# A two-layer graph attention kernel: other slots for the first iteration's low parts, W2 folding and x parts, and a second projection split at its last head

### Which function is being tuned?

```python
def gat_layer(x, mask, W, a_src, a_dst, bias, concat):
    xl = (x @ W).reshape(B, N, H, F)
    asrc = jnp.einsum('bnhf,hf->bnh', xl, a_src)
    adst = jnp.einsum('bnhf,hf->bnh', xl, a_dst)
    e = jax.nn.leaky_relu(asrc[:, :, None, :] + adst[:, None, :, :], 0.2)
    e = jnp.where(mask[..., None], e, -1e9)
    attn = jax.nn.softmax(e, axis=1)
    out = jnp.einsum('bsdh,bshf->bdhf', attn, xl)
    ...
    return out + bias
mask = (adj > 0) | jnp.eye(N, dtype=bool)[None]
h = jax.nn.elu(gat_layer(x, mask, W1, att_src1, att_dst1, b1, concat=True))
h = gat_layer(h, mask, W2, att_src2, att_dst2, b2, concat=False)
x = _layernorm(x + h)
```

### What was edited?

Four constants that pin work of the first iterations to slots are changed. The low parts of head 2 (`low_part_first`, q = 2) go from one batch in slot 3 to one in each of slots 1 to 8, those of head 3 from one batch in slot 6 to one in each of eight slots from 8 to 19. The attention columns of W2 (`fold2`) go from slots 24 to 31 to slots 13 to 20. Four x tiles of graph 2, which iteration 0 splits in parts, go from slots 33 to 39 to slots 22 to 30. ScalarE's copy of the projection of graph 1, which overwrites what the low parts read, waits for each low part instead of for all. `project2` is cut in the first three heads, which wait for the ELU of head 2 alone, and the last head, which waits for that of head 3; in the last iteration this is done for pairs of blocks.

```diff
--- before.py
+++ after.py
@@ -57,15 +57,16 @@
     L_PROJ1_SPREAD = (1, 3, 6, 9, 12, 14, 17, 20)
     L_PARTS_FIRST = (1, 5, 7, 9, 10, 12, 13, 15)
     L_PARTS_AHEAD = (33, 35, 37, 39)
+    L_PARTS_SECOND = (22, 25, 28, 30)
     L_PARTS = (8, 10, 13, 16)
     L_CHAIN1 = 21
     L_GROW1 = 28
-    L_FOLD2 = 3 * T
+    L_FOLD2 = T + 5
     L_PARAMETERS = S1 + 3
     L_FIRST_BOUNDS = T + 1
     L_NORMS1 = tuple(range(T + 5, 3 * T + 5, 2))
     L_BOUNDS1 = S1 - 3
-    L_FIRST_LOW = (None, None, 3, 6)
+    L_FIRST_LOW = (None, None, tuple(range(1, T + 1)), tuple(L - 1 for L in L_PROJ1))
     L_CHAIN2 = 0
     L_GROW2 = 8
     L_JUDGE = S1
@@ -341,8 +342,9 @@
                     parts.append((1, L_PARTS_FIRST.index(L)))
                 if 1 <= i < B - 1 and L in L_PARTS:
                     parts.append((i + 1, XR + L_PARTS.index(L)))
-                if 0 <= i < B - 2 and L in L_PARTS_AHEAD:
-                    parts.append((i + 2, L_PARTS_AHEAD.index(L)))
+                ahead = L_PARTS_AHEAD if i >= 1 else L_PARTS_SECOND
+                if 0 <= i < B - 2 and L in ahead:
+                    parts.append((i + 2, ahead.index(L)))
                 return parts
 
             def turned(b, n):
@@ -661,11 +663,17 @@
                         pe.wait_ge(z_ready, i * GROUPS + m // GB)
                     nc.tensor.transpose(htr_ps[:, (m % GB) * P:(m % GB + 1) * P], z0[:, m % 4, :], ident[:]).then_inc(htr_done, 1)
 
-                def project2(i, n):
+                def project2_heads(i, n, heads):
+                    for c in heads:
+                        last = nc.tensor.matmul(proj2_bank(i, n)[:, 0:V2W], hT[:, c, n * P:(n + 1) * P], w2[:, c, :],
+                                                start=(c == 0), stop=(c == FC - 1))
+                    return last
+
+                def project2_first_heads(i, n):
                     if split and n == 0 and first(i, 1):
                         pe.wait_ge(w2_ready, 1)
                     if n % GB == 0:
-                        pe.wait_ge(hT_ready, i * GROUPS + ((H - 1) * T + n) // GB + 1)
+                        pe.wait_ge(hT_ready, i * GROUPS + ((H - 2) * T + n) // GB + 1)
                     if n >= 2:
                         pe.wait_ge(v2_raw, i * T + n - 1)
                     elif has(i)[2] and n == 1 and not split:
@@ -674,10 +682,12 @@
                         pe.wait_ge(v1_raw, (i + 2) * T)
                     else:
                         pe.wait_ge(v2_raw, i * T)
-                    for c in range(FC):
-                        last = nc.tensor.matmul(proj2_bank(i, n)[:, 0:V2W], hT[:, c, n * P:(n + 1) * P], w2[:, c, :],
-                                                start=(c == 0), stop=(c == FC - 1))
-                    last.then_inc(proj2_done, 1)
+                    project2_heads(i, n, range(FC - 1))
+
+                def project2_last_head(i, n):
+                    if n % GB == 0:
+                        pe.wait_ge(hT_ready, i * GROUPS + ((H - 1) * T + n) // GB + 1)
+                    project2_heads(i, n, (FC - 1,)).then_inc(proj2_done, 1)
 
                 def turn_amax1(i):
                     pe.wait_ge(amax_ready, i + 2)
@@ -811,8 +821,13 @@
                             if l1 and L == htr_slot[m]:
                                 transpose_h(i, m)
                         if l1 and L >= S1:
-                            for n in proj2_blocks(i, L):
-                                project2(i, n)
+                            blocks = proj2_blocks(i, L)
+                            for n in blocks[0::2]:
+                                two = blocks[n - blocks[0]:n - blocks[0] + 2]
+                                for m in two:
+                                    project2_first_heads(i, m)
+                                for m in two:
+                                    project2_last_head(i, m)
                         if ends(i) and L == L_CHAIN2_LAST - 1:
                             turn_amax2(B)
                         if ends(i) and L == L_CHAIN2_LAST:
@@ -888,8 +903,8 @@
                     src_a, src_b = proj1_banks(i, n)
                     if n == 0 and not first(i, 0):
                         act.wait_ge(v1_ready, b * T)
-                        if split and first(b, 2):
-                            act.wait_ge(first_lo, (H - 1) * T)
+                    if split and first(b, 2) and not first(b, 1):
+                        act.wait_ge(first_lo, (H - 2) * T + n + 1)
                     nc.scalar.mul(raw1[:, n, 0:HF // 2], src_a[:, 0:HF // 2], unit1 * VSCALE)
                     nc.scalar.mul(ab[:, n, :], src_a[:, HF // 2:WA], unit1)
                     nc.scalar.mul(raw1[:, n, HF // 2:HF], src_b[:, 0:HF // 2], unit1 * VSCALE).then_inc(v1_raw, 1)
@@ -1440,9 +1455,10 @@
                         if split and first(i, 0) and L == SLOTS:
                             for n in range(T):
                                 low_part_first(n, 1)
-                        if split and first(i, 1) and l1 and L in L_FIRST_LOW:
-                            for n in range(T):
-                                low_part_first(n, L_FIRST_LOW.index(L))
+                        if split and first(i, 1) and l1:
+                            for q in range(2, H):
+                                if L in L_FIRST_LOW[q]:
+                                    low_part_first(L_FIRST_LOW[q].index(L), q)
                         if split and first(i, 1) and l1 and L == L_FIRST_BOUNDS:
                             dve.wait_ge(norms1_ready, T)
                             take_bounds(bounds1_taken, 1, 0, 0)
```

### Where does the old version spend its time?

One profiled execution on the slowest core, in us unless ns is written; L12 is line 12 of the kernel. 1 busy time (PEld: TensorE's weight loads), 2 busy tenths in 40 slices (PEclk: granted clock), 3 DMA queues, 4 the chain that ended last, 5 costly groups with the idle time before them and its releaser, 6 DMA issues.

```text
span 844.1 us, 24474 instructions
## 1 busy us (share of the span) xinstructions
PE 790.2 (94%) x9337; PEld 722.9 (86%) x9337; DVE 713.3 (85%) x1587; ACT 545.0 (65%) x1666; POOL 162.6 (19%) x235
## 2 busy tenths in 40 slices
PE   7769978999999999999999999999999999999895
PEld 6669967998899988998899988899889988989784
DVE  4797788798988989799888989889887988996395
ACT  4756684777758676776858676676857767554231
POOL 0000000001620046000630126100540016211231
PEclk9779999999999999999999999999999999999998
DMA  8229232335234342454224352453332341330011
GB/s 270 99 58 186 76 98 64 90 127 171 70 108 135 100 144 72 120 145 145 82 91 101 114 176 75 119 160 105 104 105 74 121 164 57 96 102 2 14 38 55
DMA packets 75470, 89.27 MB, mean 106 GB/s; under 512 B 35984, under 2 KB 62288, under 8 KB 75344
## 3 DMA queue, kind: packets, MB, share of 16 engines
q1 hardware_dynamic: 75344, 87.62, 34.7%
HBM read 71.70 MB, written 8.55 MB: 95 GB/s over the span
## 4 chain that ended last, share of the span: by engine, by line
PE 57%; DVE 26%; issue 6%; ACT 4%; POOL 4%; DMA 2%; SPq 0%; POOLq 0%; DVEq 0%; ACTq 0%
PE acc L716 11%; PE acc L718 11%; PE pair_ps L678 11%; PE acc L717 11%; DVE p L1143 7%; PE pair_ps L654 7%; DVE p L1152 6%; DVE v L1362 2%; PE htr_ps L662 2%; DVE hT L1165 2%; DMA y<-in_x_dram 2%; POOL rstd L1071 1%; PE acc L654 1%; POOL rstd L1069 1%; DVE v L1352 1%
## 5 line engine op out<-in xcount | busy, mean ns | idle before, releaser
L716 PE MATMUL acc<-v,p 128*128 128x129 f16 (+1 forms) x2528 | 499.3, 232 | 9.5 <-DVE v L1352 3.4
L718 PE MATMUL acc<-v,p 128*128 128x129 f16 (+1 forms) x2528 | 498.9, 231 | 0.0
L717 PE MATMUL acc<-v,p 128*128 128x129 f16 (+1 forms) x2528 | 498.6, 231 | 0.0
L1143 DVE SCALAR_TENSOR_TENSOR p<-G,ug,mask 128x1024 f32<-128x1024 f32 x248 | 317.3, 1280 | 1.9 <-DMA G<-g_rows 1.9
L716 PEld LDWEIGHTS acc<-v,p 128*128 128x128 f16 x2528 | 250.5, 99 | 19.6 <-DVE v L1352 5.4
L717 PEld LDWEIGHTS acc<-v,p 128*128 128x128 f16 x2528 | 249.4, 99 | 14.0
L718 PEld LDWEIGHTS acc<-v,p 128*128 128x128 f16 x2528 | 247.7, 98 | 6.6
L678 PE MATMUL pair_ps<-w,hT 128*128 128x258 f32 x512 | 123.0, 386 | 9.6 <-DVE hT L1165 7.8
L837 ACT ACTIVATE z<-acc,rden 128x128 f32<-128x128 f32 x256 | 89.2, 368 | 48.3 <-DVE rden L1157 46.7
L1078 POOL TENSOR_TENSOR y<-y,bias 128x256 f32<-128x256 f32 x48 | 42.7, 894 | 390.7 <-DMA y<-in_x_dram 390.2
L678 PEld LDWEIGHTS pair_ps<-w,hT 128*128 128x128 f32 x512 | 94.0, 192 | 24.6 <-DVE hT L1165 9.9
(11 more groups left out here) (171 smaller groups left out, 962.9 us busy)
## 6 DMA issues: line engine op xcount, KB each, us to landing
adj<-in_adj_dram SPq DMA_DIRECT2D x64, 512.0 KB, 4.9
G<-g_rows SPq DMA_DIRECT2D x38, 512.0 KB, 4.1
x_t<-in_x_dram SPq DMA_DIRECT2D x64, 128.0 KB, 3.9
y<-in_x_dram SPq DMA_DIRECT2D x48, 128.0 KB, 4.2
out_dram<-y SPq DMA_DIRECT2D x48, 128.0 KB, 1.7
raw<-in_x_dram SPq DMA_DIRECT2D x16, 128.0 KB, 3.5
out_dram<-raw SPq DMA_DIRECT2D x16, 128.0 KB, 1.8
xT<-x_parts SPq DMA_TRANSPOSE x56, 2.5
```

The lines of the kernel that those rows point to most:

```text
L716: nc.tensor.matmul(dst, p_hi, v_lo, start=(s == 0), stop=False)
L717: nc.tensor.matmul(dst, p_hi, v_hi, start=False, stop=False)
L718: return nc.tensor.matmul(dst, p_lo, v_hi, start=False, stop=(s == T - 1))
L1143: nc.vector.scalar_tensor_tensor(out=p[:, (par + u) % 2, s, :], in0=pair_ps[:] if in_psum else G1[:, u % 2, :], scalar=ug1[:, par, 0, s * ...
```

### How fast was the old version?

| what | before |
|---|---|
| time, median of 3 runs | 844.67 us (840.13 to 845.95) |
| the profiled execution: time, span | 846.24 us, 844.1 us |
| TensorE (PE) busy | 790.2 us, 94% of the span |
| VectorE (DVE) busy | 713.3 us, 85% |
| ScalarE (ACT) busy | 545.0 us, 65% |
| the chain that ended last | PE 57%, DVE 26%, issue 6%, ACT 4% |
| mean of one: weight tile p on DVE (L1143) | 1280 ns |
| mean of one: square of a projected block on ACT (L990) | 383 ns |

### What was expected?

VectorE was taken to set the pace in two first-iteration stretches, TensorE to bound the stages of six projection waits. Gains 2.4 + 1.7 + 2.5 + 1.8 = 8.4 us, taken as 8: 836.7 us, range 831.5 to 842.

### Did it help?

Change in run time: -1.1%.

The changed kernel takes 834.93 us (median of 6 runs, 833.51 to 837.61); the kernel before took 844.92 us in its 6 runs. The ratio is 0.9887, 95% interval 0.9871 to 0.9903: 1.1% faster, 10 us. The forecast was 836.7 us.

A forecast was written before the change was run, and what follows sets the result against it.

The forecast's parts named there:

- Low parts: First iteration before the second head: nine low parts fewer on VectorE, where TensorE waits, gain 2.4 us.
- nine parts at 0.27 us, and VectorE sets the pace: Before the second head: VectorE busy 16.50 of 16.50 us; seven low parts instead of sixteen come first, 2.4 us off.
- x parts: Before the second iteration: four x parts of 0.41 us each leave VectorE, with some ScalarE work; counted as 1.7 us gain.
- the DMAs that transpose the split tiles: In SyncE's queue just ahead of the G rows' loads; holding the rows up 3 us was part of the 846 us case.
- The six passes in the middle: Second projection's six other waits share 2.8 us in TensorE-bound stages; three heads ahead of the wait gain 2.5 us.
- The last pass: Twelve of 32 instructions run inside the 2.81 us wait, worth at most 2.8 us; less bank waits, 1.8 us gain.
- Pairs of blocks fill both PSUM banks: Last iteration: the third block waits for a square and a copy, some 0.38 us each; about 0.5 us lost, twice.
- The first pass's projection: First iteration's second projection: its 2.21 us of waiting lie where VectorE sets the pace, and gain nothing.
- The folding: W2 folding moved to slots where TensorE is full and VectorE has room: should cost little.

### Why was the prediction right, and which of its terms were not?

The forecast was 836.7 us, with a sum of 8.4 us of gain cut to 8; the kernel gained 10 us, from 844.92 to 834.93 us. The direction and the main places were right. The main cause is the second projection cut at its last head: with all four heads of the projection put behind the wait again, and nothing else changed, the kernel took 839.74 us, 4.8 us more. Held against the kernel before, which was timed beside each of them, its ratio is 0.9934 and the changed kernel's 0.9887, which makes 4.0 us ("by the ratios" below), give or take 2. (The traces would make it 6.9 us from the start of pass 1 to the last projected block, 4.3 in the middle passes and 2.6 in the last, but that execution took 842.91 us, the slowest of its four; the place is shown, the exact size is not.) The second cause is the low parts taken off VectorE in the first head: with the two batches alone put back it took 837.94 us, 3.0 us more (2.5 us by the ratios). The folding of W2 and the x parts, moved to other slots, together bring nothing that the timed runs resolve.

- **Low parts, forecast 2.4 us, measured 3.0 us.** The step "nine parts at 0.27 us, and VectorE sets the pace" held: in the trace 3.1 us came back by block 16 with the batches, most of it those nine parts. The step counted only VectorE. TensorE waits longer with the batches, and its granted clock was then 0.79 in the 8 us after the first head, with the single parts 1.00; whether this is the rest of the 3.1 us no run separates. The Trainium skill ("TensorE: Matmul & The Clock Gate", Part 1) says that the default is the throttled state and activity lifts it, with 1.2 and 2.4 GHz as the two states; the windows agree, 0.50 and 1.00 being those levels and the values between being mixes within a window.
- **x parts, forecast 1.7 us, measured nothing.** Putting them back alone gave 834.44 us against 834.93 us. The forecast had taken four splits of x tiles off VectorE ahead of the second pass, which is right (1.35 us by the traces). It had also named the DMAs that transpose the split tiles and now stand ahead of the G rows (a small store and then a load, for which the first weight tile waits), but charged them almost nothing. In this pair of traces that tile came 1.79 us later with the parts early: the store and load took 8.8 us from the store's issue to the tile, against 7.7 us with the parts late, with the DMA share at 1.03 and 0.17 while the store was under way, and the store itself was issued 0.69 us later. In six traces with early parts the 8.8 us range from 8.0 to 10.3 us, so the direction is shown and the size is not.
- **The six passes in the middle, forecast 2.5 us, 4.3 us in the traces.** The mechanism, three heads run ahead of the wait for the last head's ELU, was right; the size was read from the wrong number. In pass 1 the wait is written as 0.47 us, but from the start of the transposition before it to the first matmul of the projection it was 0.74 us, and is 0.11 us; with 0.10 us of shorter matmuls that is 0.73 us in the pass looked at; the six passes gave 4.27 us together. With the projection whole again 4.32 us came back in the same passes.
- **The last pass, forecast 1.8 us, 2.4 us in the traces up to the last projected block.** Pairs of blocks fill both PSUM banks, and the third block waits for one: this was named, at 0.5 us in each of two groups, and cost TensorE 0.67 us in each (two matmuls start 0.79 and 0.32 us after the one before, where they otherwise follow at 0.22 us); ScalarE's two copies in a row add 0.4 us at the end. What outweighs this is the clock, which the forecast left out: before, it was 0.50 and 0.77 in the 4.2 us behind the wait, a loss of about 2.20 x 0.50 + 2.00 x 0.23 = 1.6 us. With the waiting time filled by matmuls that are thrown away, and all 32 instructions still behind the wait, the clock stayed at 1.00. With the whole projection put back the clock was 0.76 and 0.50 there again. The pairing itself was not needed: with single blocks the kernel took 834.62 us.
- **The first pass's projection, forecast as no gain.** Its wait of 2.21 us lies where VectorE sets the pace, so the forecast gave it nothing. This stays open. The start of pass 1 moves by up to 1.9 us between two executions of the same instructions, so the 1.9 us by which it moved with the projection whole again can't be put down to the projection. A low clock may be part of it: in that trace it was 0.66 in the 4 us around the end of the 2.20 us wait, where the kernel before had 1.00.
- **The folding, forecast at little.** Alone put back it gave 835.60 us, 0.7 us more (0.9 us less by the ratios), with 1.42 us lost in its old slots in the trace; no gain of it is shown in the time.

The parts put back one at a time give 4.8 + 3.0 + 0.7 - 0.5 = 8.0 us of the 10 us by the medians, and only 4.0 + 2.5 - 0.9 - 1.5 = 4.1 us of 9.5 us by the ratios. The rest lies in the scatter of these runs and in what the parts share, and was not told apart. That the forecast came so near is in part luck, since its errors had opposite signs: 1.7 us too much for the x parts, and about 3 us too little for the rest (0.6 us for the low parts, 1.8 us in the middle passes, 0.6 us in the last).

### What carries over to other kernels?

Look for work that needs only a part of what a wait guards and run that part ahead: here three of four heads, in each of eight passes, for the price of one more wait. Count a short TensorE wait from the start of the matmul before it and not by the idle time alone, and read the granted clock behind it: where it has fallen, add what the next matmuls lose. Before moving small DMAs, look at what else must land in the new place: a store and load that stand in a chain can lose what the engine gains.

### What was not expected of the hardware?

The length of one idle time of TensorE did not tell what the granted clock did. In the last pass it fell to 0.50 after 2.81 us and stayed at 1.00 after 1.51 us. In the first pass of the kernel before it stayed at 1.00 after 2.21 us (the first row below, from just before that wait's end), and with the projection whole again it was 0.66 after 2.20 us at the same place (the second row). At the end of the first pass of the changed kernel it fell after two idle times of 1.90 us with three matmuls between them (the last two rows):

```profile
123.00:127.00 4.00, 3.79 (x17) 3.33 (x18) 4.00 (x9) 4.00 (x17) 0.00 (x0) 1.00 0.18 37
123.00:127.00 4.00, 3.74 (x11) 3.06 (x12) 4.00 (x9) 2.85 (x12) 0.00 (x0) 0.66 0.02 4
...
128.00:131.50 3.50, 0.34 (x3) 0.17 (x3) 3.50 (x12) 0.00 (x0) 0.00 (x0) 1.00 0.00 1
131.50:135.00 3.50, 3.45 (x30) 3.32 (x31) 2.83 (x6) 0.00 (x0) 0.00 (x0) 0.51 0.86 288
```

And the DMA share told little of the traffic or of a small transfer's time: it was 1.03 while only 75 GB/s were moved, and at a share of 0.96 a 16 KB store released its waiter once after 3.26 us and once after 5.5 us.
